# A reordered prologue of an attention kernel: two row groups and the weights first, three value blocks placed in the loop

**Profile.** The page is one execution under the profiler, slowest core; times in us unless marked ns, Lnnn a source line. Parts: engine busy times, 40 slices in busy tenths (PEclk is TensorE's granted clock), DMA queues, the critical chain, the costliest instruction groups (busy, mean ns, idle before and its releaser), DMA issues. The chain is left out here.

```text
span 511.3 us, 7259 instructions; the slowest of 8 cores (507.5 to 511.3 us)
## 1 busy us (share of the span) xinstructions
PE 465.1 (91%) x2679; PEld 245.1 (48%) x2679; DVE 282.7 (55%) x520; ACT 264.5 (52%) x407; POOL 316.3 (62%) x183
## 2 busy tenths in 40 slices
PE   6899999989999998999999899999995699948995
PEld 2554444545444554444444454444552454515695
DVE  6465455646555464565546465465458545593523
ACT  3865455545554564465464555454435565342554
POOL 3538786868777986888888689788944922000000
PEclk9799999999999999999999999999995889988999
DMA  3200000201010010114101001000006600000000
GB/s 100 44 12 1 1 22 11 58 1 32 21 22 23 11 30 0 32 38 43 29 6 33 3 20 34 1 21 7 16 0 168 161 1 1 2 0 1 0 3 10
DMA packets 31575, 13.06 MB, mean 26 GB/s; under 512 B 17450, under 2 KB 28468, under 8 KB 31540
## 3 DMA queue, kind: packets, MB, share of 16 engines
q1 hardware_dynamic: 31540, 12.60, 10.3%
HBM read 12.34 MB, written 0.19 MB: 25 GB/s over the span
## 5 line engine op out<-in xcount | busy, mean ns | idle before, releaser
L992 POOL TENSOR_TENSOR key_sum<-key_sum,probs 128x1024 f32<-128x1024 f32 (+1 forms) x96 | 222.4, 2317 | 52.0 <-ACT probs L633 44.2
L777 DVE TENSOR_REDUCE maxima<-mx 128x2 f32<-128x1024 f32 x120 | 146.7, 1222 | 98.3 <-PE mx L337 98.2
L633 ACT ACTIVATE probs<-scores 128x1024 f32<-128x1024 f32 x128 | 124.3, 1023 | 63.3 <-PE scores L382 51.1
L403 PE MATMUL pv<-probs,v 128*64 128x512 f32 x512 | 123.8, 605 | 0.0
L337 PE MATMUL mx<-ka,q_hi 64*128 64x512 f32 x248 | 63.6, 509 | 12.1 <-DVE maxima L777 11.0
L403 PEld LDWEIGHTS pv<-probs,v 128*64 128x64 f32 x512 | 31.1, 136 | 55.1 <-issue 48.6
L382 PE MATMUL scores<-q_hi,kd_hi 64*128 64x512 f32 x256 | 54.1, 418 | 0.0
L382 PE MATMUL scores<-q_hi,kd_lo 64*128 64x512 f32 x256 | 50.7, 390 | 0.0
L382 PE MATMUL scores<-q_lo,kd_hi 64*128 64x512 f32 x256 | 50.5, 389 | 0.0
L337 PEld LDWEIGHTS mx<-ka,q_hi 64*128 64x128 f32 x248 | 23.5, 185 | 53.2 <-DVE maxima L777 34.2
L992 POOL TENSOR_TENSOR key_sum<-probs 128x1024 f32<-128x1024 f32 (+1 forms) x16 | 37.3, 2333 | 9.1 <-ACT probs L633 9.1
(11 more groups left out here) (338 smaller groups left out, 653.4 us busy)
## 6 DMA issues: line engine op xcount, KB each, us to landing
inv_sum<-inv_sums SPq DMA_DIRECT2D x28, 128.0 KB, 2.9
w_raw<-in_L_ffn_W_dram SPq DMA_DIRECT2D x8, 256.0 KB, 5.7
w<-in_L_ffn_W_dram SPq DMA_DIRECT2D x8, 256.0 KB, 6.9
w_raw<-in_L_attn_W_qkv_dram SPq DMA_DIRECT2D x8, 128.0 KB, 2.4
sum_cols<-row_sum SPq DMA_DIRECT2D x56, 1.0 KB, 1.7
x<-in_L_attn_data_dram SPq DMA_DIRECT2D x4, 128.0 KB, 3.5
probs<-in_L_attn_W_qkv_dram SPq DMA_DIRECT2D x2, 256.0 KB, 5.1
w_out<-in_L_attn_W_out_dram SPq DMA_DIRECT2D x1, 512.0 KB
```

The costliest lines, as they stand in the source:

```text
L403: last = nc.tensor.matmul(pv[HALF[h], :], v[:, kt, cols], probs[:, u % RING, h, :], start=kt == 0, stop=kt == KEY_TILES - 1)
L633: nc.scalar.activation(probs[:, u % RING, :, :], scores[u % 2][:, :, :], ACT.Exp, scale=HD ** -0.5).then_inc(s["exp_done"], 1)
L777: nc.vector.tensor_reduce(maxima[:, i // 2, :, i % 2], mx[:, :, :], X, ALU.max).then_inc(s["mx_free"], 1)
L992: nc.gpsimd.tensor_tensor(key_sum[half % 2][:, heads, :], old, probs[:, u % RING, heads, :], ALU.add).then_inc(s["keys_added"], 1)
```

**Timings so far.**

| What | Value |
|---|---|
| time, median of 3 runs | 514.29 us (513.12 to 514.53) |
| the profiled execution, its time | 513.11 us |
| its span, slowest core | 511.3 us |
| PE busy | 465.1 us (91%) |
| DVE busy | 282.7 us (55%) |
| ACT busy | 264.5 us (52%) |
| POOL busy | 316.3 us (62%) |
| PE busy from 0 to 31 us | 24.59 us |
| PE busy from 79 to 140 us | 59.42 us |
| PE busy from 322 to 382 us | 57.96 us |

**Task.**

```python
x = x + _layernorm(_L0_attn_ref(_layernorm(x, axis=-1), ...), axis=-1)    # where the change acts
...
def _L0_attn_ref(data, W_qkv, b_qkv, W_out, b_out):    # data (2, 1024, 128), 16 heads of 64
    qkv = data @ W_qkv + b_qkv
    q = qkv[:, :, :DIM].reshape(n, l, H, HD)
    k = qkv[:, :, DIM:2 * DIM].reshape(n, l, H, HD)
    v = qkv[:, :, 2 * DIM:].reshape(n, l, H, HD)
    scores = jnp.einsum('nqhd,nkhd->nhqk', q, k)
    attention = jax.nn.softmax(scores / jnp.sqrt(jnp.float32(HD)), axis=3)
    out = jnp.einsum('nhql,nlhd->nqhd', attention, v).reshape(n, l, DIM)
    return out @ W_out + b_out
```

**Modification.** The load of the first pair's weights is issued behind the second row group, not behind the fourth. PE projects keys and queries of the first 512 tokens as soon as two groups are turned, and turns groups 2 and 3 behind that, around the first maxima; the maxima stand ahead of the pieces that stood between them. ACT and DVE follow that order. The value blocks 5, 6 and 7 of the first 512 columns leave the prologue and come into periods 0 to 2; the two bias pieces move to periods 4 and 6, and the blocks of the other 512 columns are spread over the first four pairs in place of two. The warming matmuls are 9, 3 and 2 in place of 8, 2, 2 and 2.

```diff
@@ -43,6 +43,7 @@
 
 CHAIN = [6, 7, 4, 5, 2, 3, 0, 1]
 CHAIN_FROM = CHAIN[0] * P
+FIRST_V = 5
 
 EXPERTS = 8
 M0, H0 = 64, 256
@@ -98,30 +99,30 @@
         i = 2 * (n % UNIT_PERIODS)
         first, second = [("max", half + 1, i)], [("max", half + 1, i + 1)]
     if p == 0:
-        early = [("proj", 2 * st - 2)] if st else [("bias_row", 0)]
+        early = [("proj", 2 * st - 2)] if st else [("v", 5, 0)]
         late = [("ka", st + 1, 0)] if nxt else []
     elif p == 1:
-        early = [("sum", 2 * st - 1)] if st else [("bias_wide", 0)]
+        early = [("sum", 2 * st - 1)] if st else [("v", 6, 0)]
         late = [("ka", st + 1, 1)] if nxt else []
     elif p == 2:
         early = [("q", st + 1, 0)] if nxt else []
-        late = [("v", 4 * st)] if st < 2 else []
+        late = [("v", 2 * st, 1)] if 0 < st < 4 else [("v", 7, 0)] if st == 0 else []
     elif p == 3:
         early = [("kd", st + 1, 0)] if nxt else []
         late = [("row", 2 * st + 1)]
     elif p == 4:
-        early = [("proj", 2 * st - 1)] if st else []
+        early = [("proj", 2 * st - 1)] if st else [("bias_row", 0)]
         late = [("q", st + 1, 1)] if nxt else []
     elif p == 5:
         early = [("sum", 2 * st)] if nxt else [("token_sum", 2 * st)]
         late = [("kd", st + 1, 1)] if nxt else []
     elif p == 6:
-        early = [("v", 4 * st + 1)] if st < 2 else []
-        late = [("v", 4 * st + 2)] if st < 2 else []
+        early = [("v", 2 * st + 1, 1)] if 0 < st < 4 else [("bias_wide", 0)] if st == 0 else []
+        late = [("v", 0, 1)] if st == 0 else []
         if not nxt:
             second = [("token_proj", 2 * st)]
     elif p == 7:
-        early = [("v", 4 * st + 3)] if st < 2 else []
+        early = [("v", 1, 1)] if st == 0 else []
         late = [("row", 2 * st + 2)] if nxt else []
     return first, second, early, late
 
@@ -259,7 +260,8 @@
             for g in range(GROUPS):
                 tiles = slice(g * XG, (g + 1) * XG)
                 sp.dma_start(m.x[:, tiles, :], rows[:, tiles, :]).then_inc(s["x_loaded"][g], 16)
-            load_pair(sp, m, s, 0)
+                if g == 1:
+                    load_pair(sp, m, s, 0)
             for c in range(2):
                 cols = slice(2 * HEADS * HD + c * BANK, 2 * HEADS * HD + (c + 1) * BANK)
                 sp.dma_start(wv_raw[:, C[c]], m.inputs["W_qkv"][:, cols]).then_inc(s["wv_loaded"][c], 16)
@@ -368,7 +370,7 @@
                     pe.wait_ge(s["first_lo"], 3)
                     pe.wait_ge(s["first_free"], FIRST_MAXIMA)
                 elif u == 1:
-                    pe.wait_ge(s["v_copied"], KEY_TILES)
+                    pe.wait_ge(s["v_copied"], FIRST_V)
                 elif u == 4:
                     pe.wait_ge(s["first_lo"], 4)
                 if st > 0:
@@ -397,7 +399,9 @@
                 if kt == 0:
                     wait(pe, s["raw_ready"], half)
                     if half == HALVES // 2:
-                        taken(("v", KEY_TILES - 1))
+                        taken(("v", KEY_TILES - 1, 1))
+                if half == 0 and kt >= FIRST_V:
+                    taken(("v", kt, 0))
                 for h in range(2):
                     cols = slice(st * P + h * HD, st * P + (h + 1) * HD)
                     last = nc.tensor.matmul(pv[HALF[h], :], v[:, kt, cols], probs[:, u % RING, h, :],
@@ -486,9 +490,9 @@
                     nc.tensor.matmul(out[:, 0:P], m.ones[0:1, :], bias_row[:, :], start=True, stop=True
                                      ).then_inc(s["misc_full"], 1)
                 elif what == "v":
-                    if name[1] == 0:
+                    if name[1:] == (0, 1):
                         pe.wait_ge(s["wv_split"], 2)
-                    project_v(take(name), name[1], 1).then_inc(s["misc_full"], 1)
+                    project_v(take(name), name[1], name[2]).then_inc(s["misc_full"], 1)
                 elif what == "ka":
                     pe.wait_ge(s["w_split"], name[1] + 1)
                     project_hi(take(name), name[1], name[2]).then_inc(s["misc_full"], 1)
@@ -496,43 +500,43 @@
                     project_qk(take(name), what, name[2]).then_inc(s["misc_full"], 1)
 
             pe.wait_ge(s["ident_ready"], 2)
-            keep_warm(nc, m, pv, 8)
-            for g in range(GROUPS):
-                turn_x(g)
-                if g < GROUPS - 1:
-                    keep_warm(nc, m, pv, 2)
+            keep_warm(nc, m, pv, 9)
+            turn_x(0)
+            keep_warm(nc, m, pv, 3)
+            turn_x(1)
+            keep_warm(nc, m, pv, 2)
+            pe.wait_ge(s["w_hi_ready"], 1)
+            pe.wait_ge(s["data_hi"], 2)
+            project_hi(pv, 0, 0).then_inc(s["first_ka"], 1)
             pe.wait_ge(s["w_split"], 1)
             pe.wait_ge(s["data_lo"], 2)
             beside(("q", 0, 0))
-            project_hi(pv, 0, 0).then_inc(s["first_ka"], 1)
-            for i in range(FIRST_MAXIMA):
-                find_first_max(i)
-                if i == 0:
-                    pe.wait_ge(s["data_lo"], GROUPS)
-                    pe.wait_ge(s["ka_ready"], 1)
-                    project_hi(pv, 0, 1).then_inc(s["first_ka"], 1)
-                    turn_chain(1)
-                    turn_chain(0)
-                elif i == 1:
-                    beside(("q", 0, 1))
-                    turn_chain(2)
-                elif i == 2:
-                    first_v(0)
-                    first_v(1)
-                elif i == 3:
-                    pe.wait_ge(s["chain_lo"], 3)
-                    beside(("kd", 0, 0))
-                elif i == 4:
-                    first_v(2)
-                    first_v(3)
-                elif i == 5:
-                    beside(("kd", 0, 1))
-                elif i == 6:
-                    first_v(4)
-                    first_v(5)
-                else:
-                    first_v(6)
-                    first_v(7)
+            turn_x(2)
+            find_first_max(0)
+            turn_x(3)
+            find_first_max(1)
+            pe.wait_ge(s["data_hi"], GROUPS)
+            pe.wait_ge(s["ka_ready"], 1)
+            project_hi(pv, 0, 1).then_inc(s["first_ka"], 1)
+            pe.wait_ge(s["data_lo"], GROUPS)
+            beside(("q", 0, 1))
+            find_first_max(2)
+            turn_chain(1)
+            turn_chain(0)
+            find_first_max(3)
+            turn_chain(2)
+            first_v(0)
+            find_first_max(4)
+            pe.wait_ge(s["chain_lo"], 3)
+            beside(("kd", 0, 0))
+            find_first_max(5)
+            first_v(1)
+            first_v(2)
+            find_first_max(6)
+            beside(("kd", 0, 1))
+            find_first_max(7)
+            first_v(3)
+            first_v(4)
             pe.wait_ge(s["filled"], 1)
             shift_row(0)
 
@@ -648,7 +652,7 @@
                 elif what == "ka":
                     keys_for_maxima(got(name), name[1], name[2]).then_inc(s["misc_free"], 1)
                 elif what == "v":
-                    nc.scalar.copy(v[:, name[1], C[1]], got(name)[:, :]).then_inc(s["misc_free"], 1)
+                    nc.scalar.copy(v[:, name[1], C[name[2]]], got(name)[:, :]).then_inc(s["misc_free"], 1)
                 elif what == "row":
                     nc.scalar.copy(shift[:, :], got(name)[:, :]).then_inc(s["misc_free"], 1)
                 elif what == "sum":
@@ -661,40 +665,37 @@
             root(0)
             root(1)
             take_x(0)
+            split_weights(0)
+            take_x(1)
             root(2)
-            take_x(1)
+            act.wait_ge(s["first_ka"], 1)
+            keys_for_maxima(pv, 0, 0).then_inc(s["ka_ready"], 1)
             root(3)
-            split_weights(0)
+            lead_q(("q", 0, 0))
             take_x(2)
             take_x(3)
-            lead_q(("q", 0, 0))
-            act.wait_ge(s["first_ka"], 1)
-            keys_for_maxima(pv, 0, 0).then_inc(s["ka_ready"], 1)
             whole(("q", 0, 0))
             act.wait_ge(s["first_ka"], 2)
             keys_for_maxima(pv, 0, 1).then_inc(s["ka_ready"], 1)
+            nc.scalar.activation(inv_tok[:, 0, 1:2], m.eps[:, 0:1], ACT.Exp)
             split_v_weights(0)
-            nc.scalar.activation(inv_tok[:, 0, 1:2], m.eps[:, 0:1], ACT.Exp)
+            lead_q(("q", 0, 1))
+            whole(("q", 0, 1))
             take_chain(0, 1)
             take_chain(1, 0)
-            lead_q(("q", 0, 1))
-            whole(("q", 0, 1))
             take_chain(2, 2)
             first_v(0)
-            first_v(1)
             lead_k(("kd", 0, 0))
             whole(("kd", 0, 0))
+            first_v(1)
             first_v(2)
-            first_v(3)
             lead_k(("kd", 0, 1))
             whole(("kd", 0, 1))
             split_weights(1)
+            first_v(3)
             first_v(4)
-            first_v(5)
+            fetch(("row", 0))
             split_v_weights(1)
-            first_v(6)
-            first_v(7)
-            fetch(("row", 0))
 
```

(13 more changed lines are left out.)

**Forecast.** PE was taken to bound the kernel before and after. The terms -2.5 +0.9 -0.5 +0.5 -0.3 us gave about -1.9 us, hence 512.5 us, 80% between 510.3 and 514.6.

**Outcome.** The kernel needs nearly the same time, 0.48% more.

The kernel after takes 516.23 us (median of 4 runs, 516.12 to 516.59), the kernel before 513.93 us beside it. The ratio is 1.0048 with a 95% interval of 1.0029 to 1.0067: slower by about half a per cent.

What follows compares the result with a forecast made beforehand.

Steps and rivals of the forecast that it cites:

- The stretch at half clock stays as it is: Prologue, 10 to 20 us: the stretch at 1.2 GHz, costing about 3.4 us, stays; were it gone, time near 509 us.
- The way to a slower time that the prediction named: Prologue: gaps around the early projections bring a second low stretch, 3.4 us more, ending near 515.8 us; slower given 0.07.
- Key and query projections 2 to 3 us earlier bring the first score earlier: Prologue: DVE reaches w_lo near 9.5 us, behind two row groups, so PE's key and query projections start 2 to 3 us sooner.
- Three value blocks leave for 2.4 us and cost that in the loop, less 0.3 us: Prologue to loop: three blocks of 0.79 us move, 2.4 us come back, except perhaps 0.3 us falling into idle loop slots.
- The second query projection may wait 0.5 us for DVE: Prologue: DVE takes the first maximum ahead of this projection's remainders, so PE may newly wait, 0.5 us lost.
- the value copy in period 0 holds up the next key projection about as long as the bias piece did: Loop, period 0: a value copy can delay the next key projection about as long as the bias piece did.

**Why the prediction was wrong.**

The forecast was 512.5 us (510.3 to 514.6), faster with a chance of 0.55; it came out at 516.23 us against 513.93 us.

**The main cause of the slower time is TensorE's clock in the prologue.** In the new order PE's waits there lie in other places: on the slowest core 1.98 us ahead of the first value block, on three others about 2 us around the early projections. Behind them the granted clock falls to 1.2 GHz, and a projection matmul takes 0.63 us in place of 0.40 us. Averaged over the eight cores, PE spent 8.96 us at half clock ahead of its first score, against 1.71 us in the profiled execution of before and 4.86 us where only the three blocks were moved and the old order kept. With 22 dummy matmuls in these gaps, and nothing else changed, no core had any half clock there, the first score came at 28.42 us in place of 30.38 us, and the kernel took 514.05 us (513.02 us of the kernel before beside it) in place of 516.23 us (513.93 us beside it): the ratio to the kernel before went from 1.0048 to 1.0018. The two ratios' intervals just touch (1.0029 to 1.0067, 1.0006 to 1.0030); the mean core span over all compared executions is clearer: 509.8 us before, 513.1 us after, 510.7 us with the gaps filled. So the clock makes about 2 of the 3.3 us.

The Trainium skill, "TensorE: Matmul & The Clock Gate", section "What's actually happening", says that a monitor of the engine's recent activity passes half or all of the clock's pulses, and that the window it looks at runs freely and is not reset when a kernel starts. The traces are in line with this: cores that run the same program had from 3.4 to 13.7 us at half clock ahead of the first score.

The forecast was a sum: the first score 4.0 us earlier (1.6 from the early start, 2.4 from three blocks fewer), the loop 2.1 us longer, together -1.9 us. Measured in means over the cores, with the clock held by the dummies, the first score came 1.6 us earlier and the loop was 3.3 us longer; and the clock, which the sum left as it was, took 2.0 us. Step by step:

- *The stretch at half clock stays as it is.* This step failed, by 2.0 us at the first score. It was read from core 5 of the kernel before, one of two cores with 6.8 us at half clock; the other six had none. On the slowest core its length did stay, but it moved under denser work. In the kernel before, the two cores that had it reached the first score 1.2 us behind the mean of the other six (30.95 against 29.74 us), and not the 3.4 us that was reckoned. In the kernel after, the three cores with 5.4 to 5.6 us of it between the first `kd` projection and the first score took 9.0 us for this piece, against 6.66 us at full clock: 2.4 us. The way to a slower time that the prediction named, a second low stretch behind the gaps around the early projections, is in the main what happened; it was given too small a chance, 0.07. That the 515.8 us named for it lies near the measured time is in part luck, as it still counted 1.9 us as won that never came.
- *Key and query projections 2 to 3 us earlier bring the first score earlier.* This step failed as well, and by as much. Its first half was about right: the first maximum came 1.84 us earlier. But the first score does not follow the maxima. It follows the `kd` projection, which needs the differences of neighbouring row groups (the chain), and so all four groups. Their last group was now normalised at 12.41 us in place of 9.92 us, so that ACT had the keys of the second 512 tokens only 0.49 us earlier; and POOL's second `q_lo` stood ahead of the remainders of these differences. So this projection came 0.76 us later, at 22.12 us, and with the clock held still 0.4 us later, where the sum had 1.6 us earlier. With the gaps filled and the chain's copies and remainders put back ahead of the second query projection's on ACT and POOL, it came 1.1 us sooner after the first maximum, and the kernel took 513.21 us, level with before. It then took 8.76 us from the first maximum, against 7.82 us before; the traces put this 0.9 us between the first maximum and ACT's copy of those keys (2.75 against 1.81 us). No run changed DVE's order by itself.
- *Three value blocks leave for 2.4 us and cost that in the loop, less 0.3 us.* Where the clock was full, the piece behind the first `kd` projection shrank by 2.03 us (8.69 to 6.66), and the first four pairs of the loop grew by 2.81 us: +0.8 us and not -0.3. Of the 2.81 us, 2.5 are the three blocks themselves (the first pair takes 46.5 us, and 44.0 us with only these blocks back in the prologue). The other 0.3 us belong to the new places of the bias pieces and of the other column half, which the sum put at nothing. With the clock held and the blocks put behind the last maximum, both sides measured 2.4 to 2.5 us, and the time did not change beyond its interval. No idle slots took them.
- *The second query projection may wait 0.5 us for DVE; the value copy in period 0 holds up the next key projection about as long as the bias piece did.* Both were right: 0.40 us, and 0.77 us against 0.59 us.

So about a microsecond of the loss is left with the clock held. The traces put it on the loop, 3.3 us longer, and on a first score only 1.6 us earlier. On its own, though, each half of the change was as slow as the whole: the new order with the three blocks left in the prologue 1.0066 (1.0045 to 1.0087), the moved blocks in the old order 1.0059 (1.0043 to 1.0075). In the second the blocks had covered DVE's last maximum, PE stood 1.59 us in their place, and the clock fell at the start of the loop on four cores. That is another gap than those of the kernel after.

What stays open is why these gaps lower the clock and the old ones mostly did not. Six cores of the kernel before stood 1.57 us ahead of the first value block and 1.2 us ahead of the first maximum and kept 2.4 GHz, and PE's idle time up to the first `kd` projection was the same in both kernels (4.1 and 4.0 us). Which single gap counts on which core is open too, as all were filled at once; and so is whether filling the gaps of the kernel before would make that faster, which was not tried.

**What to carry to other kernels.**

Before work is moved, ask what waits it was covering and where the new ones will lie. Here waits of 1 to 2 us cost their own length and then, by core, 3.4 to 13.7 us at half clock, while waits of 1.2 and 1.6 us in the old order left six cores at full clock. An early start of one product is worth nothing until the last input of the next one is earlier too, so follow the first score back through every engine, POOL's order included. And read the granted clock on all cores before a low stretch is put into a sum: one core's stretch may be another core's nothing, and what it costs shows in the cores that have none (1.2 us for 6.8 us at half clock here, not 3.4).

**What the runs showed of the hardware.**

Useless matmuls made the program faster: 22 of them, about 5 us of PE time (8 in 1.90 us, 4 in 1.04 us), took the ratio to the kernel before from 1.0048 to 1.0018 and the mean core span from 513.1 to 510.7 us. Swapping two copies on ACT made, on one core, a 2.0 us wait into one of 1.0 us and a 0.9 us wait into one of 2.9 us, and moved the ratio from 1.0048 to 1.0081 (intervals that overlap).

Behind the attention the clock hardly counts: the kernel after had 30.4 us at half clock there and before 26.5 us, yet the stretch took 126.07 against 126.47 us. The third to seventh head pair of the kernel before, all at 2.4 GHz, are equal over pairs and cores within 0.1 us (43.61 to 43.68 us). With the gaps filled, the fourth and fifth pair took together 0.55 us more on average than in the kernel after (45.69 and 43.94 us against 45.43 and 43.65 us), with no half clock there; on core 5 the waits that PE had in this stretch were for DVE's maxima, and what set them off was not found.
